# Chunk edge by one masked product over a ring of 16 d rows, and the transposes of a step as products with the identity

**Profiler page.** How to read it: one execution, slowest core, us unless ns; L and a number is a source line. 1 busy time by engine, 2 the same in 40 slices (tenths; PEclk the granted TensorE clock), 3 DMA queues, 4 the chain that set the end, 5 groups by cost and what they waited for, 6 DMA issues and landing times. The chain is left out here.

```text
span 1806.4 us, 98069 instructions; the slowest of 8 cores (1786.7 to 1806.4 us)
## 1 busy us (share of the span) xinstructions
PE 1530.2 (85%) x43269; PEld 984.0 (54%) x43269; DVE 666.0 (37%) x2411; ACT 488.2 (27%) x2122; POOL 488.0 (27%) x955
## 2 busy tenths in 40 slices
PE   5888546288989899998988898989899999998898
PEld 2555314155566566665655555656566565665632
DVE  7445567323333233332332323323233233332243
ACT  3234324122222222222222222222222222222154
POOL 0000211452423333424324142332332424320010
PEclk9789655599999999999999999999999999999789
DMA  1000001300000000000000000000000000000100
GB/s 32 1 1 2 5 2 52 55 10 9 9 10 8 10 8 10 9 10 8 10 8 10 8 10 9 9 10 8 10 8 10 9 10 8 9 8 8 25 1 12
DMA packets 50940, 20.34 MB, mean 11 GB/s; under 512 B 36742, under 2 KB 49110, under 8 KB 50518
## 3 DMA queue, kind: packets, MB, share of 16 engines
q1 hardware_dynamic: 49062, 13.51, 3.9%
q10 hardware_dynamic: 1456, 0.56, 0.2%
HBM read 7.98 MB, written 1.48 MB: 5 GB/s over the span
## 5 line engine op out<-in xcount | busy, mean ns | idle before, releaser
L1978 PE MATMUL rec_bank<-rec_state,rec_h_diag 128*4 128x128 f32 x7968 | 300.2, 273 | 50.3 <-ACT rec_h_diag L1779 45.3
L2025 PE MATMUL rec_bank<-rec_state_turned,rec_y_diag 128*4 128x128 f32 x7936 | 282.8, 272 | 15.4 <-DVE rec_y_diag L1880 10.7
L1946 PE MATMUL rec_bank<-rec_c_own,rec_d_row 128*32 128x32 f32 (+8 forms) x4984 | 227.5, 266 | 23.1 <-DVE rec_d_row L1892 18.7
L1650 POOL COPY rec_h_cols<-rec_h_diag 128x16 f32<-128x16 f32 x248 | 52.4, 211 | 651.3 <-PE rec_bank L1988 651.3
L1978 PEld LDWEIGHTS rec_bank<-rec_state,rec_h_diag 128*4 128x4 f32 x7968 | 169.7, 86 | 92.1 <-ACT rec_h_diag L1779 70.5
L2025 PEld LDWEIGHTS rec_bank<-rec_state_turned,rec_y_diag 128*4 128x4 f32 x7936 | 168.2, 85 | 89.7 <-DVE rec_y_diag L1880 81.3
L1768 ACT ACTIVATE rec_h_row<-rec_bank 16x128 f32<-16x128 f32 x248 | 66.3, 267 | 430.1 <-PE rec_bank L1995 377.8
L1604 POOL TENSOR_TENSOR rec_c_own<-rec_c_raw,rec_sel_row 128x512 f32<-128x512 f32 (+3 forms) x240 | 174.1, 733 | 0.0
L1946 PEld LDWEIGHTS rec_bank<-rec_c_own,rec_d_row 128*32 128x32 f32 x4984 | 108.8, 110 | 80.1 <-DVE rec_d_row L1892 37.2
L1768 ACT ACTIVATE rec_y_row<-rec_bank 8x64 f32<-8x64 f32 x248 | 52.9, 213 | 364.7 <-PE rec_bank L2042 364.7
L1863 DVE SCALAR_TENSOR_TENSOR rec_om<-rec_h_diag,rec_tg 128x16 f32<-128x16 f32 x248 | 44.7, 180 | 229.8 <-ACT rec_tg L1781 229.8
(11 more groups left out here) (385 smaller groups left out, 2566.8 us busy)
## 6 DMA issues: line engine op xcount, KB each, us to landing
rec_d_rows<-rec_d_row SPq DMA_DIRECT2D x992, 2.0 KB
rec_y_rows<-rec_y_row SPq DMA_DIRECT2D x248, 2.0 KB
rec_h_rows<-rec_h_row SPq DMA_DIRECT2D x248, 8.0 KB
tab_gates_all<-between_gates_by_batch SPq DMA_DIRECT2D x8, 248.0 KB
tok_xin<-in_x_dram SPq DMA_DIRECT2D x2, 512.0 KB, 5.0
rec_ab_col<-between_ab SPq DMA_DIRECT2D x2, 512.0 KB
moe_wr<-in_L_ffn_W_dram SPq DMA_DIRECT2D x2, 512.0 KB
rec_c_raw<-between_c_windows SPq DMA_DIRECT2D x60, 8.0 KB
```

Of the source, the lines that this page charges most:

```text
L1650: e.tensor_copy(ap(Hcol, k, [B * CH, 2], [CH, B]), by_key).then_inc(h_kept, 1)
L1946: mm = e.matmul(bank[q][grp(j), 32 * (k + lo):32 * (k + hi)], drow[:, t % 2, 32 * j:32 * j + 32], Cm[q][:, SLOTS[k] + lo:SLOTS[k] + hi, :] ...
L1978: mm = e.matmul(psP[low(g, 4), :], hdiag[:, own:own + 4], SM[now][:, hf, 2 * g + u, :], start=(hf == 0 and u == 0), stop=(hf == 1 and u == 1))
L2025: e.matmul(psB[low(2 * hf + v, 4), :], ydiag[:, v, 4 * u:4 * u + 4], SMT[now][:, 2 * u + v, hf, :], start=(u == 0), stop=False)
```

**Old kernel.**

- median of 3 runs: 1807.28 us
- profiled execution: 1808.18 us, span 1806.4 us
- spans of the 8 cores: 1786.7 to 1806.4 us
- mean granted TensorE clock of a core: 0.932 to 0.943
- busy: PE, PEld: 85%, 54%
- busy: DVE, ACT, POOL: 37%, 27%, 27%

**Computes.**

```python
def _mlp(params, z):
    W0, W1, P0, P1 = params
    h = z @ W0 + z @ P0
    h = jax.nn.silu(h)
    return h @ W1 + h @ P1
...
def loss_fn(params, kk, vv):
    pred = _mlp(params, kk)
    return jnp.mean((pred - vv) ** 2)

def step(carry, xs):
    cp, cm = carry
    k_t, v_t, q_t, a_t, th_t, e_t = xs
    g = jax.vmap(jax.grad(loss_fn))(cp, k_t, v_t)
    s = lambda c: c[:, :, None]
    nm = jax.tree_util.tree_map(lambda m, gg: m * s(e_t) - s(th_t) * gg, cm, g)
    np_ = jax.tree_util.tree_map(lambda p, m: p * (1.0 - s(a_t)) + m, cp, nm)
    out_t = jax.vmap(_mlp, in_axes=(0, 0))(np_, q_t)
    ...
_, ys = jax.lax.scan(step, (cur_p, cur_m), xs)
```

**Patch.** Gradient rows of a chunk now go to a ring (`Dring`, two halves of 128 partitions by 256, in which a partition is a batch and one of 16 steps). At the edge one product over a half of the ring, with a table masked to own batches (`edge_own`, from a new scratch table `CE`), replaces the products by batch; its first slot is done at the edge and the rest in the next three steps. SyncE copies the ring's rows into `Drow` during steps 1 to 4 of the next chunk, and `block_terms` run only in steps 7 to 14. The `first_weights` move from steps 7, 12, 13, 14 to 3 to 6. Two transposes of a step (h, slope) become one product with the identity in four column groups, for which GpSimd puts h into free columns of the slope tile, and the transpose of y becomes a product with 64 columns of the identity.

```diff
+def store_edges(nc, e, CW, CE, c, part, stored):
+    R, row, slot, k = part
+    t = slice(CH * c + CH, CH * c + 2 * CH)
+    for s in range(2):
+        e.dma_start(CE[c, :, slot:slot + k, s, :].rearrange("b k t -> k b t"), CW[row:row + k, R, :, s, t]).then_inc(stored, 16)
+def copy_parts(c):
+    return [(b, *part) for part in product_parts(c) for b in range(B)]
...
-    FIRST = (AHEAD, 12, 13, 14)
+    FIRST = (3, 4, 5, 6)
+    EDGES = ((0, 1), (1, 3), (3, 9), (9, CH))
+    COPY = 1
...
 # GpSimd
+                def edge_weights(c):
+                    e.wait_ge(raw_in, RAW_DMA * (c + 1))
+                    e.wait_ge(gathered, c + 1)
+                    e.tensor_tensor(edge_own[:, :, :, :], ap(edge, 0, [1, CH], [0, B], [CH, 2]),
+                                    own_batch[:, :].unsqueeze(1).unsqueeze(3).to_broadcast([128, CH, B, 2]), ALU.mult).then_inc(edge_set, 1)
...
+                    e.wait_ge(h_ready, t + 1)
+                    e.tensor_copy(ap(hsp, HROW, [1, 2], [2, B]), by_key).then_inc(h_spread, 1)
                     e.wait_ge(scored, t + 1)
...
+                        if i == CH - 3:
+                            edge_weights(c)
 # SyncE
+                        e.wait_ge(edge_set, c)
+                        load_edge(e, c)
...
+                    if c + 3 < NCH and 7 <= i < 7 + len(product_parts(c + 2)):
+                        store_edges(nc, e, CW, CE, c + 2, product_parts(c + 2)[i - 7], stored)
+                        n_stored += 2
...
                     if i == CH - 1:
-                        e.wait_ge(gathered, c + 2)
+                        e.wait_ge(gathered, c + 1)
+                        if c:
+                            e.wait_ge(kept_in, copied(c))
                     for j in QUAD:
-                        e.dma_start(Drow[t % TL:t % TL + 1, t // TL, j % 2:B:2, HALF * (j // 2):HALF * (j // 2) + HALF], drow[32 * j:32 * j + 4, t % 2, :]).then_inc(d_in[t % 2], 16)
+                        e.dma_start(bass.AP(Dring[q], (CH * (j % 2) + k) * HID + HALF * (j // 2), [[2 * CH * HID, 4], [1, HALF]]), drow[32 * j:32 * j + 4, t % 2, :]).then_inc(d_in[t % 2], 16)
+                    if 0 < c < NCH - 1 and COPY <= i < AHEAD - 1:
+                        if i == COPY:
+                            landed(e, d_in, D_DMA, CH * c + CH - 1 - CH)
+                        parts = copy_parts(c - 1)
+                        n = -(-len(parts) // (AHEAD - 1 - COPY))
+                        for b, R, row, slot, rows in parts[n * (i - COPY):n * (i - COPY) + n]:
+                            e.dma_start(Drow[row:row + rows, R, b, :], Dring[(c - 1) % 2][CH * b + slot:CH * b + slot + rows, :]).then_inc(kept_in, 16)
 # ScalarE
-                        e.wait_ge(h_turned, t + 1)
-                        copy(hrow[:, t % 2, :], psH).then_inc(h_out, 1)
+                        copy(hrow[:, t % 2, :], psSp[0:32, :]).then_inc(h_out, 1)
 # TensorE
+                def edge_terms(c, lo, hi):
+                    for hf in range(2):
+                        for g in QUAD:
+                            mm = e.matmul(outputs(c + 1)[grp(g), lo:hi, hf, :], Dring[c % 2][:, HALF * hf + 32 * g:HALF * hf + 32 * g + 32],
+                                          edge_own[:, lo:hi, :, :].rearrange("p t b s -> p t (b s)"), start=False, stop=True, skip_group_check=True)
+                    return mm
...
-                        e.transpose(psH, ap(hdiag, 0, [HSTEP, 2 * B]), ident[:, :]).then_inc(h_turned, 1)
+                        e.wait_ge(h_spread, t + 1)
                         e.wait_ge(sloped, t + 1)
-                        e.transpose(psSp, hsp[:, :], ident[:, :]).then_inc(turned, 1)
+                        for g in QUAD:
+                            mm = e.matmul(psSp[grp(g), :], hsp[:, grp(g)], ident[:, :], start=True, stop=True)
+                        mm.then_inc(turned, 1)
...
-                    e.transpose(psYr, ycur[:, t % 2, :], ident[:, :]).then_inc(y_turned, 1)
+                    e.matmul(psYr, ycur[:, t % 2, :], ident[:, 0:D], start=True, stop=True).then_inc(y_turned, 1)
...
-                    old = (CH * c - 1) // TL if c else 0
+                    old = range(-(-(CH * c - 1) // TL)) if c and c + 1 < NCH else ()
                     if ends:
+                        e.wait_ge(edge_set, c + 1)
                         landed(e, d_in, D_DMA, t)
-                        for R in range(old, (t + TL - 1) // TL):
-                            for b in range(B):
-                                mm = block_terms(c + 1, R, b)
-                        mm.then_inc(gathered, 1)
+                        edge_terms(c, *EDGES[0])
+                    if c and 0 <= i < len(EDGES) - 1:
+                        mm = edge_terms(c - 1, *EDGES[i + 1])
+                        if i == len(EDGES) - 2:
+                            mm.then_inc(gathered, 1)
+                    if i == AHEAD and old:
+                        e.wait_ge(kept_in, copied(c))
+                    if AHEAD <= i < AHEAD + B and len(old) > 1:
+                        block_terms(c + 1, 1, i - AHEAD)
...
-                        if i == AHEAD:
-                            landed(e, d_in, D_DMA, old * TL)
                         if AHEAD <= i < AHEAD + B and old:
-                            for R in range(old):
-                                block_terms(c + 1, R, i - AHEAD)
+                            block_terms(c + 1, 0, i - AHEAD)
```

More of the change, by code:

```diff
@@ L1237, in store_weights, with table_layer @@
     ins.then_inc(stored, 16)
-def table_layer(nc, KQ, GT, CW, Wth, UE, zP, AD, AC, CD, WD, GD, ahead):
+def table_layer(nc, KQ, GT, CW, Wth, UE, zP, AD, AC, CD, CE, WD, GD, ahead):
     with ExitStack() as ctx:
@@ L1308, in _ @@
                     e.dma_start(CD[NCH - 1, :, s, used_slots:, :].rearrange("b k t -> b (k t)"), zero[:, 0:(CH - used_slots) * CH]).then_inc(stored, 16)
-                n += 3
+                e.dma_start(CE[0, :, 0:1, :, :].rearrange("b k s t -> b (k s t)"), zero[:, 0:2 * CH]).then_inc(stored, 16)
+                n += 4
                 for c in (0, NB - 1):
@@ L1379, in _ @@
                     store_products(nc, e, CW, CD, 1, part, ahead)
+                for c in range(2):
+                    for part in product_parts(c):
+                        store_edges(nc, e, CW, CE, c, part, ahead)
                 e.wait_ge(weighed, 2 * len(pairs))
@@ L1457, in ap, with recurrent_layer @@
     return bass.AP(t, off, [[row, t.shape[0]]] + [list(q) for q in dims])
-def recurrent_layer(nc, CW, Wth, UE, zP, AD, AC, CD, WD, VD, HB, W0, P0, W1, P1, ahead):
+def recurrent_layer(nc, CW, Wth, UE, zP, AD, AC, CD, CE, WD, VD, HB, W0, P0, W1, P1, ahead):
     STEPS = L + 1
@@ L1473, in recurrent_layer @@
     HSTEP = 6
+    HROW = 8
     YSTEP = 5
@@ L1496, in recurrent_layer @@
         Drow = sb("d_rows", [TL, 2, B, HID])
+        Dring = [sb(f"d_ring{q}", [128, HID]) for q in range(2)]
+        edge, edge_own = sb("edge", [128, 2, CH]), sb("edge_own", [128, CH, B, 2])
         crow0 = sb("c_raw_first", [128, 2, CH, CH])
@@ L1506, in recurrent_layer @@
         tg, om = sb("tg", [128, 2 * 2 * B]), sb("om", [128, 2, B])
-        hdiag, hsp, hspr, hrow = sb("h_diag", [128, 2 * B * HSTEP]), sb("slope", [128, 128]), sb("slope_rows", [128, 128]), sb("h_row", [2 * B, 2, HALF])
+        hdiag, hsp, hspr, hrow = sb("h_diag", [128, 2 * B * HSTEP]), sb("slope", [128, 128]), sb("slope_rows", [128, 128]), sb("h_row", [32, 2, HALF])
         scm, scb = sb("sc", [128, 2 * B]), sb("sc_back", [128, B])
@@ L1515, in recurrent_layer @@
         psY, psSc, psScb = bank[6][:, 0:16], bank[6][:, 16:32], bank[6][:, 32:40]
-        psH, psYr, psSp = bank[7][0:2 * B, 0:HALF], bank[7][0:B, 128:256], bank[7][:, 256:384]
+        psYr, psSp = bank[7][0:B, 128:192], bank[7][:, 256:384]
         spare = bank[3:6]
@@ L1527, in recurrent_layer @@
         scored, weighed, forward, rowed = sem("scored"), sem("scores_weighed"), sem("forward"), sem("pred_rowed")
-        turned, slope_in, h_turned, h_out = sem("slope_turned"), sem("slope_rows_copied"), sem("h_turned"), sem("h_row_copied")
+        turned, slope_in, h_spread, h_out = sem("slope_turned"), sem("slope_rows_copied"), sem("h_spread"), sem("h_row_copied")
         y_ready, y_spread, y_set, y_kept, read_out = (sem(n) for n in ("y_ready", "y_spread", "y_set", "y_kept", "read_out"))
@@ L1531, in recurrent_layer @@
         back, d_ready = sem("back"), sem("d_ready")
+        edge_set, kept_in = sem("edge_own_set"), sem("d_rows_kept")
         h_in, y_in, d_in = ([sem(f"{n}_landed{q}") for q in range(2)] for n in "hyd")
@@ L1539, in recurrent_layer @@
         gathered, new_terms, new_state, turn, new_turned = sem("gathered"), sem("new_terms"), sem("new_state"), sem("state_turned"), [sem(f"state_turned_copied{q}") for q in range(2)]
-        H_DMA, Y_DMA, D_DMA, RAW_DMA, V_DMA = 16, 16, 4 * 16, 4 * 16, 16
+        H_DMA, Y_DMA, D_DMA, RAW_DMA, V_DMA = 16, 16, 4 * 16, 5 * 16, 16
         weights = sem("weights")
```

(27 more changed lines are left out.)

**Outcome.** Run time went up by 3.7%.

The kernel after takes 1877.63 us (median of 4 runs, 1868.53 to 1896.88) against 1805.95 us before in the same comparison: the ratio is 1.0374, with a 95% interval of 1.0304 to 1.0444. It is slower, by some 68 us by the ratio. The spans of its cores are 1851.6 to 1866.7 us; all cores are slower, at mean granted clocks of 0.936 to 0.944 (0.932 to 0.943 before).

A forecast was written before the change was run, and what follows sets the result against it. TensorE was taken to bound the recurrent part, some 1,200 us, with SyncE's queue nearly as full. Terms 12 + 8 + 7 + 12 - 20 gave 19 us gained, less 4 kept back: 1792 us, range 1765 to 1820.

The forecast's parts named there:

- The products of older gradient rows (block products) move from the chunk edge into TensorE's idle time, so they are free: Block products, moved from the chunk edge into TensorE's idle time, were claimed to cost nothing.
- 4 us kept back for the 14 more TensorE instructions a step: In every step, 14 more TensorE instructions were allowed 4 us in all, taken off the summed gain.
- The standing still behind the burst: Soon after a chunk edge's 128 instructions TensorE stops 1.27 us; 0.8 us an edge was to be won, 12 us.
- arithmetic and stops together: At chunk edges, arithmetic was to save 5 us plus 2 in one chunk, and less standing still 12 us.
- Turning h and slope at once gives 0.05 us a step, 12 us: In each step, turning h and slope in one pass of column groups was to gain 0.05 us, 12 in 248.
- the shorter turn of y: In a chunk's first steps, it was to gain 0.1 to 0.15 us in about 70 steps, 8 us.
- SyncE's new copies make y rows late, which costs 20 us: In steps 1 to 4, copies at 0.4 us each overfill SyncE by about 1.3 us a chunk, costing 20 us.
- GpSimd's extra copy in time: GpSimd's extra copy, new in the change, was expected to be in time; no cost was given.
- The way to slower that I named: Copies cost 0.6 us each, delay y 3 us a chunk, standing still stays: 1822 us; slower by over 0.5% had 0.20.

**Why the prediction was wrong.**

The prediction was 1792 us, 15 us below the 1807.28 us of before (19 us of gains less 4 kept back), with a range of 1765 to 1820. Measured were 1877.63 us, by the ratio of 1.0374 some 68 us more than the 1805.95 us of the kernel before in the same comparison.

**The main cause.** The recurrence is held by how fast TensorE's instructions come, and the change adds 4,880 of them (two for each of 2,440 matmuls). Before and after, TensorE takes 31.4 and 31.6 matmuls a us over the same 1,200 us, so about 16 ns go by for each matmul or weight load. It stops where one block of 256 instructions has been used up and the next has not come: nine in ten of the stops for which the profile shows no other cause end 1.2 to 1.6 us after a packet of the instruction queue has landed. They rose from 28.0 to 77.9 us in that stretch, and by 59.5 of the 67.8 us that the whole recurrence grew. Three runs bear it out. Zero products put into idle time of the kernel before (3,520 instructions, 0.13 us of engine time in 110 steps) cost 50 us. Wide ones that hold TensorE longer, 0.22 us, but are 880 instructions, cost 12 us. And with the block products' 5,376 instructions taken out of the kernel after it took 1801.10 us, 0.9995 of the kernel before. The Trainium skill, "Runtime: NRT & Kernel Launch", section "Instruction fetch mechanics", gives blocks of 16 KiB or 256 instructions; the packets of 16.4 KB, with 256 instructions of TensorE in the trace for each, agree. It holds the crossing to be mostly hidden, and this case's trace decides otherwise.

**The products of older gradient rows (block products) move from the chunk edge into TensorE's idle time, so they are free: wrong, and the costliest step.** They are indeed in idle time. But 16 more matmuls in a step are 32 instructions, and idle time of the engine is not spare delivery. Steps 7 to 14, into which they went, lost 55 us. Besides, the new way needs more products in all: 1,344 block products and 480 at the edges, where there were 1,472.

**4 us kept back for the 14 more TensorE instructions a step: the right term, far too small.** It treated them as a trifle. With only the turns of h, slope and y made products with the identity, 3,472 instructions more, the kernel took 1839.05 us, by the ratio 34 us above before.

**The standing still behind the burst: rightly read, then wrongly used.** I took the stop of 1.27 us behind a chunk edge for instructions fetched too slowly, and expected that spreading the burst would give some of it back. At the edge it did: the edge's step and the one after won 43 us, where I had summed 19 for arithmetic and stops together. What I failed to ask is whether the rate was nearly used up in plain steps too. It could be read off before: a step of the recurrence has 166 matmuls and takes 5.3 us on average (the 4.6 us that I took for a step is nearly the shortest), so 128 matmuls take 4.1 us, and stops one block apart in that trace come every 3.7 to 4.4 us. The burst itself, which I counted as 128 instructions, is 128 matmuls and as many weight loads, a whole block. It is only the first place where such a limit shows.

**Turning h and slope at once gives 0.05 us a step, 12 us: nothing.** The turn did get shorter, and the products with v start earlier. But the last products follow the start of VectorE's predicted rows by 0.34 or 0.35 us with or without it; I had read a step in which it was 0.39. Of the shorter turn of y, for which I had 8 us, only a part is seen: the shortest steps 1, 2 and 3 of a chunk go from 4.74, 4.69 and 4.63 us to 4.58 with the turns alone, 0.31 us in a chunk, 5 us in all.

**SyncE's new copies make y rows late, which costs 20 us: the mechanism was right, the size less.** TensorE's wait for y rows rose from 7.9 to 22.4 us. A pair of copies takes SyncE's queue 1.18 us, 0.6 us each and not 0.4; one pair, issued in the third step of a chunk of the kernel after, in the view of SyncE's queue:

```profile
1348.55 1.18 SPq L1792 DMA_DIRECT2D rec_d_rows<-rec_d_ring  x2
```

Without the copies the wait falls to 10.5 us and the kernel to 1868.70 us, by the ratios (1.0374 and 1.0317) about 10 us less, which the intervals do not tell from nothing.

**GpSimd's extra copy in time: held.** In the waits of the kernel after TensorE never waits for GpSimd, and TensorE was idle for 2.0 us in all before the turn (L2060), which needs that copy.

**The other side.** The way to slower that I named, dearer copies that delay y, was put at 1822 us; that sum leaves out the 4 us kept back, with which it is 1826. The real way was already visible in the "issue" rows, and I had priced it as a gain.

**What to carry to other kernels.**

Count the instructions of the busiest engine per us as well as its busy time. Here, where TensorE took some 31 matmuls and as many weight loads a us, small float32 products (two matmuls and two weight loads each) put into idle time still cost 14 ns for each of their instructions, and two wide products of more engine time cost a quarter of eight small ones. When idle time before matmuls is put down to nothing, count the instructions from one such stop to the next, and compare the stops' ends with the packets of the instruction queue: a constant 256 names the cause.

**What the runs showed of the hardware.**

Before, I had taken instruction delivery for something that a burst upsets. The runs show a rate: over 1,200 us the kernels of this study executed 37,152 to 38,224 matmuls, 31.0 to 31.9 a us, whatever was changed in them, while TensorE's busy time ranged from 1014.1 to 1110.0 us. With the weight loads that is one block of 256 instructions in 4.0 to 4.1 us. Single steps go faster (155 matmuls in 4.58 us; in a chunk's last step of the kernel before 291 in 6.27 us) where blocks happen to be there.

The packet records show the pace directly. In all eight kernels the instruction queue's packets start 3.96 to 4.08 us apart on average in that stretch, on the slowest core never under 3.2 us in the whole trace, and between the end of one and the start of the next lie at least 2.2 us. A packet takes 1.0 to 1.1 us (median). After it has landed it takes some 1.4 us until a stopped TensorE goes on, and some 1.3 us more until the next packet starts: 3.8 us in all, an estimate from these medians. So for most of the time no instructions are on their way, and transfer is not what limits them. The pace is the same without the copies by SyncE (3.96 us). Why the next packet is not asked for sooner stays open.
